# Weights of six stages loaded beside the norm ahead of them, x in four parts, the output by batch, and a zeroing moved into the first attention

## The chip, the cores and the metric

The kernel runs on one core of a Trainium2 chip. A core has five engines with a program each: TensorE (PE in the profile; PEld is its weight load), VectorE (DVE), ScalarE (ACT), GpSimd (POOL) and SyncE (SP), which here only issues DMAs. They meet by semaphores. The metric is device time in microseconds from the first instruction of a run to its last, as the median of the runs.

## The reference

A chain of eight residual layers over x, 8 batches of 512 tokens with 256 channels, in float32. `ctx` is a second sequence of the same shape.

```python
x = x + deformable_attention(layernorm(x), ctx, mask)        # L0x: 16 heads, 5 sampled points each
x = x + top1_experts(layernorm(x))                           # L0f: 14 experts, 256 -> 512 -> 256, gelu
x = x + attention(layernorm(x), ctx) @ Wo.T + bo             # L1x: 16 heads of 16
x = x + quantised_ffn(layernorm(x))                          # L1f: 256 -> 1024 -> 256, uint8 x int8
x = x + attention(layernorm(x), ctx) @ W_O                   # L2x: 16 heads of 64
x = x + channel_mix(layernorm(x))                            # L2f: r * (relu(k)**2 @ Wv)
x = x + masked_attention(layernorm(x), ctx) @ Wo.T + bo      # L3x: 16 heads of 16
x = x + causal_rope_attention(rmsnorm(x, g1)) @ w_o          # L3f, first half
x = x + top2_capacity_experts(rmsnorm(x, g2))                # L3f, second half: 8 experts
return x
```

## The kernel before

x stays in SBUF for the whole program (`x_res`, 128 partitions x 32 tiles x 256). Each layer is one stage or several, and each stage is a block: every engine has its own list of instructions, and `end_stage` closes it by clearing the stage's semaphores and a barrier of all engines. No instruction of a stage starts before the one ahead has ended on every engine. The stages stand in this order: load, then for each layer a norm and what follows it, then store. Within a stage, order is written out by hand, engine by engine, with semaphores between them. DMAs that SP issues go into one queue in the order of its list; GpSimd's go into another.

- `load_stage` brings x in with one DMA of 4 MB (line 81). SP then issues a DMA of 7.5 MB that writes zeros to `sorted_tokens` in HBM (line 85), the rows that the expert layers later sort tokens into. The block ends when x has landed. Only the expert layer waits for the zeros (`sorted_zeroed`).
- `norm_stage` goes through x in four groups of 8 tiles: DVE takes moments (`bn_stats`, line 149), DVE, ACT and GpSimd scale, TensorE transposes, ACT copies the result to `normed_T`. It touches only SBUF; SP has next to nothing to issue in it.
- Every other stage keeps its weights in tensors of its own. SP issues their loads as the first thing in the stage, and the engines wait for the semaphore `weights` or `loaded`.
- `deformable_stage` (L0x) goes through the batches, and in each through eight head pairs. For each head pair SP spreads rows of indices over the partitions (`index_all<-index_rows`, line 1459), about one head pair ahead, GpSimd gathers rows of a key-value table in HBM, DVE blends them. SP also writes that table for the next batch (`kv_table<-kv_rows`).
- `stacked_attention_stage` serves L1x, L3x and the attention of L3f. It splits q and k into three bfloat16 parts each, writes them to HBM (`write_parts`, line 2179), and reads them back stacked, so that one matmul covers all parts of a score. Rows of ones belong to those stacks; SP copies them in from `row_of_ones`, which DVE fills, and TensorE waits for them before its first projection, although only the scores read them:

```python
pe.wait_ge(weights, 16 * len(loads))
pe.wait_ge(prepared, 1)
pe.wait_ge(cleared, 6)
pe.wait_ge(ones_in, 64)
```

  SP waits for `ones_in` too, ahead of `write_parts`. `prepared` is set by DVE's first work on mask, biases and `future`; `cleared` by six fills.
- `wide_attention_stage` (L2x), `quantised_stage` (L1f) and `channel_mix_stage` (L2f) wait for all their weights at the head of the engine that starts: TensorE, DVE and DVE.
- `sparse_experts_stage` ends, in L3f, by gathering expert results tile by tile (GpSimd) and adding them to x (DVE, line 2970); `added` counts finished batches. `store_stage` then writes x out in one DMA of 4 MB (line 306).

Of the kernel before, what the change touches and what calls it, by code (L numbers as in the profile page):

```python
# [5 lines left out]
F32 = mybir.dt.float32  # L6
# [21 lines left out]
SLOTS0, SLOT_ROWS = 30, 30 * 2 * P  # L28
CAP = 320
# [3 lines left out]
class Core:  # L33


    def __init__(self, nc, ctx, dram):
# [18 lines left out]
        self.ctx_pending = False  # L55
        self.stage_sems = []

# [16 lines left out]
def load_stage(nc, C, with_ctx):  # L74

    zeros_made = C.sem("zeros_made")
    loaded, made, memset_done = C.sem("loaded"), C.sem("made"), C.sem("memset")
    with nc.Block() as block:
# [22 lines left out]
def norm_stage(nc, C, keep=None, gain=None, layer=True, src=None, rows=None):  # L101
# [10 lines left out]
    with ExitStack() as ctx:  # L112
# [23 lines left out]
        with nc.Block() as block:  # L136
            @block.sync
            def _(sp):
                if gain is not None:
                    sp.dma_start(gain_row[:], gain.partition_broadcast(P)).then_inc(gain_loaded, 16)  # L140
                if C.ctx_pending:
                    sp.wait_ge(C.ctx_loaded, 16)
                    C.ctx_pending = False

            @block.vector
            def _(dve):
                def moments(g):
                    for t in range(GT):
# [52 lines left out]
                for g in range(GROUPS):  # L201
                    moments(g)
                    if g:
# [3 lines left out]
                        elif g > 1:  # L207
                            scale(g - 2)
                invert(GROUPS - 1)
# [100 lines left out]
def wide_attention_stage(nc, C, w):  # L310
# [12 lines left out]
    with ExitStack() as ctx:  # L323
# [5 lines left out]

        W = {m: sb(f"w_{m}", [P, DK, H * HD]) for m in "qkv"}  # L330
        wo = sb("w_o", [P, G, D])
# [15 lines left out]
        weights, kv_staged, cleared = C.sem("weights"), C.sem("kv_staged"), C.sem("cleared")  # L347
# [39 lines left out]
        with nc.Block() as block:  # L387
            @block.sync
            def _(sp):
                for m in "qkv":  # L390
                    sp.dma_start(W[m][:], w[m].rearrange("(c p) n -> p c n", p=P)).then_inc(weights, 16)
                sp.dma_start(wo[:], w["o"].rearrange("(c p) n -> p c n", p=P)).then_inc(weights, 16)

# [363 lines left out]
def channel_mix_stage(nc, C, w):  # L757


    with ExitStack() as ctx:  # L760
        sb, psum = stage_tensors(nc, ctx, C.n)
        wr, wk, wv = (sb(n, [P, DK, D]) for n in ("w_r", "w_k", "w_v"))
        mu, rest = sb("mu", [P, 2, DK]), sb("one_less_mu", [P, 2, DK])
# [5 lines left out]
        weights, mixed_ready, k_ready = C.sem("weights"), C.sem("mixed_ready"), C.sem("k_ready")  # L769
        k_acted, out_ready, gate_ready, out_taken = C.sem("k_acted"), C.sem("out_ready"), C.sem("gate_ready"), C.sem("out_taken")  # L770

        with nc.Block() as block:
            @block.sync
            def _(sp):
                for to, of in ((wr, w["r"]), (wk, w["k"]), (wv, w["v"])):
                    sp.dma_start(to[:], of.rearrange("(c p) n -> p c n", p=P)).then_inc(weights, 16)
                sp.dma_start(mu[:], w["mu"]).then_inc(weights, 16)

# [269 lines left out]
def quantised_stage(nc, C, w):  # L1048
# [4 lines left out]
    with ExitStack() as ctx:  # L1053
        sb, psum = stage_tensors(nc, ctx, C.n)
        w1, w2 = sb("w1", [P, FK, D]), sb("w2", [P, DK, F])
# [4 lines left out]
        b1, b2 = sb("b1", [P, FK]), sb("b2", [P, DK])  # L1060
# [19 lines left out]
        loaded, w_ready, w_turned, w_copied = C.sem("loaded"), C.sem("w_ready"), C.sem("w_turned"), C.sem("w_copied")  # L1080
# [24 lines left out]
        with nc.Block() as block:  # L1105
            @block.sync
            def _(sp):
                sp.dma_start(w1[:], w["w1"].rearrange("(c p) d -> p c d", p=P)).then_inc(loaded, 16)
# [1997 lines left out]
```

## Time and profile before

| what | value |
|---|---|
| median of 3 runs | 6255.08 us (6253.72 to 6261.8) |
| the profiled execution | 6264.61 us, its span 6262.8 us |
| busy: TensorE | 4873.2 us, 78% of the span |
| busy: DVE | 3649.4 us, 58% |
| busy: ACT | 2149.0 us, 34% |
| busy: GpSimd | 1948.4 us, 31% |
| mean granted clock of TensorE | 0.888 |

The span runs from the first instruction to the last of one profiled execution; what lies around it is 1.8 us. Times in the trace are counted from the span's start. An instruction's idle time is that of its engine just before it, and the arrow names what ended it. SPq is SP's queue of instructions: its rows show when a DMA was issued, not when it landed. The granted clock is TensorE's, as a part of 2.4 GHz.

### The profile page before, as it was taken

What the parts mean: (1) busy time and instruction counts of PE and PEld (TensorE: products, weight loads), DVE (VectorE), ACT (ScalarE), POOL (GpSimd) and SP (SyncE); (2) the same over time, 40 slices, a digit from 0 to 9 for tenths busy, and PEclk for the clock granted to TensorE, in tenths of its full rate; (3) what the DMA queues carried; (4) which work ended last, traced back from release to release, by engine and by line L of the source; (5) the groups of instructions that cost most, each with busy time, mean ns of one, the idle gap of its engine ahead of it and who ended that gap; (6) DMA issues with size and microseconds to landing.
All of it is one profiled execution on the core that took longest, in us unless ns stands there. A gap on an engine that the chain in (4) does not pass through costs nothing. (4 is left out here: it accounts for less than half of the span.)

```text
span 6262.8 us, 85834 instructions
## 1 busy us (share of the span) xinstructions
PE 4873.2 (78%) x26576; PEld 2478.2 (40%) x26588; DVE 3649.4 (58%) x7125; ACT 2149.0 (34%) x3809; POOL 1948.4 (31%) x1730
## 2 busy tenths in 40 slices
PE   5888888864948998459999999976599958888323
PEld 3555555533733333234444444433233323444112
DVE  3877777861026665655666666665567745555602
ACT  2222222221325555233333333330365633444000
POOL 2666666643231110003334334330211101110044
PEclk7989899987978999779999999998799988999666
DMA  4333333322632221000000000000222212221035
GB/s 132 88 85 86 85 85 85 84 64 100 198 97 74 67 62 36 14 27 1 1 0 0 0 0 0 0 6 0 57 70 62 65 37 59 63 65 37 1 103 125
DMA packets 267557, 348.13 MB, mean 56 GB/s; under 512 B 109048, under 2 KB 192122, under 8 KB 262204
## 3 DMA queue, kind: packets, MB, share of 16 engines
q1 hardware_dynamic: 226620, 250.92, 14.6%
q0 software_dynamic: 40704, 94.24, 5.4%
q8 instruction: 130, 2.13, 0.1%
q14 instruction: 103, 0.84, 0.0%
HBM read 252.99 MB, written 90.70 MB: 55 GB/s over the span
## 5 line engine op out<-in xcount | busy, mean ns | idle before, releaser
L2658 DVE TENSOR_REDUCE neg_max<-ps_scores 128x1 f32<-128x512 f32 (+3 forms) x1536 | 916.5, 621 | 575.7 <-PE ps_scores L2304 313.3
L2528 ACT ACTIVATE exps<-ps_scores_T 128x512 f32<-128x512 f32 (+3 forms) x1536 | 797.9, 543 | 867.6 <-PE ps_scores_T L2319 502.6
L1519 POOL DMA_INDIRECT gathered<-kv_table,row_index x768 | 794.8, 1035 | 505.2 <-DVE sampled L1932 230.1
L2304 PE MATMUL ps_scores<-k_stack,q_stack 96*128 96x512 bf16 (+4 forms) x1536 | 570.9, 373 | 115.4 <-DVE neg_max L2658 88.8
L1712 PE MATMUL ps_picked<-ctx_T,kv_parts 128*64 128x512 bf16 x5376 | 613.7, 383 | 11.1 <-DVE ctx_T L1909 6.0
L699 DVE TENSOR_TENSOR exps<-ps_scores_T,max_spread 128x1024 f32<-128x1024 f32 x256 | 313.2, 1223 | 505.9 <-PE ps_scores_T L479 440.3
L2319 PE MATMUL ps_scores_T<-q_stack,k_stack 98*128 98x512 bf16 (+4 forms) x1536 | 555.0, 363 | 53.7 <-DMA q_stack<-max_parts 26.1
L1909 DVE TENSOR_SCALAR ctx_T<-index_all,key_numbers 128x1024 bf16<-128x1024 f16 x896 | 382.3, 489 | 199.3 <-PE ps_picked L1712 153.9
L619 ACT ACTIVATE exps<-exps 128x1024 f32<-128x1024 f32 x256 | 270.5, 1057 | 448.2 <-DVE exps L699 448.2
L1712 PEld LDWEIGHTS ps_picked<-ctx_T,kv_parts 128*64 128x64 bf16 x5376 | 294.4, 111 | 310.1 <-issue 45.0
L406 POOL TENSOR_TENSOR total<-total,exps 128x1024 f32<-128x1024 f32 x128 | 300.8, 2350 | 297.7 <-ACT exps L619 297.6
L2335 PE MATMUL ps_out<-exps,v 128*32 128x512 f32 (+3 forms) x3072 | 380.6, 568 | 1.7 <-ACT exps L2528 1.7
L2319 PEld LDWEIGHTS ps_scores_T<-q_stack,k_stack 98*128 98x128 bf16 (+1 forms) x1536 | 149.7, 98 | 513.0 <-ACT exps L2528 347.8
L2238 POOL TENSOR_TENSOR rest<-q_full,q_parts 128x512 f32<-128x512 f32 x48 | 55.4, 1154 | 896.1 <-ACTq L2509 603.7
L679 DVE TENSOR_REDUCE neg_max<-ps_scores 128x2 f32<-128x1024 f32 x256 | 310.8, 1214 | 32.7 <-PE ps_scores L458 32.7
L406 POOL TENSOR_TENSOR total<-exps 128x1024 f32<-128x1024 f32 x64 | 150.2, 2347 | 547.6 <-ACT exps L619 547.6
L479 PE MATMUL ps_scores_T<-q,k 64*128 64x512 f32 x1024 | 292.2, 638 | 0.6 <-DVE exps L699 0.6
L492 PE MATMUL ps_out<-exps,v 128*64 128x512 f32 x1024 | 277.1, 619 | 1.7 <-ACT exps L619 1.7
L2304 PEld LDWEIGHTS ps_scores<-k_stack,q_stack 96*128 96x128 bf16 (+1 forms) x1536 | 152.2, 99 | 314.4 <-DVE neg_max L2658 206.4
L458 PE MATMUL ps_scores<-k,q 64*128 64x512 f32 x1024 | 268.7, 595 | 3.8 <-DVE neg_max L679 3.1
L1574 ACT ACTIVATE picked<-ps_picked 128x512 f32<-128x512 f32 x224 | 133.2, 594 | 347.7 <-PE ps_picked L1712 245.7
L705 DVE RECIPROCAL recip<-recip 128x256 f32<-128x256 f32 x128 | 222.8, 1742 | 6.4 <-ACT recip L625 6.4
(451 smaller groups left out, 8096.5 us busy)
## 6 DMA issues: line engine op xcount, KB each, us to landing
index_all<-index_rows SPq DMA_DIRECT2D x224, 256.0 KB, 3.2
q_parts_dram<-q_parts SPq DMA_DIRECT2D x144, 128.0 KB
k_parts_dram<-k_parts SPq DMA_DIRECT2D x144, 128.0 KB
q_stack<-q_parts_dram SPq DMA_DIRECT2D x96, 192.0 KB
k_stack<-k_parts_dram SPq DMA_DIRECT2D x96, 192.0 KB
kv_table<-kv_rows SPq DMA_DIRECT2D x128, 128.0 KB
gathered<-kv_table,row_index POOLq DMA_INDIRECT x768, 2.6
q_stack<-q_parts_dram SPq DMA_DIRECT2D x96, 128.0 KB
```

Source lines behind the costliest of these rows:

```text
L406: nc.gpsimd.tensor_tensor(total[:], first[:], exps[i][:], ALU.add).then_inc(totalled, 1)
L479: ins = nc.tensor.matmul(ps_t[:, h * S:(h + 1) * S], k[u][own, i * P:(i + 1) * P], q[u][own, :], start=True, stop=True)
L679: nc.vector.tensor_reduce(neg_max[n[1] % 2][:, t * HG:(t + 1) * HG], ps_s[:].rearrange("p (h k) -> p h k", h=HG), AX_X, ALU.max, negate=Tr ...
L699: nc.vector.tensor_tensor(exps[i][:], ps_t[:].rearrange("p (h k) -> p h k", h=HG), max_spread[n[1] % 2][:], ALU.add).then_inc(shifted, 1)
L1519: nc.gpsimd.indirect_dma_start(got[x][:, t, n - pen[hp], h, :], None, table[u][hp // 2], bass.IndirectOffsetOnAxis(ap=row_idx[u][:, t, hp, ...
L1712: ins = nc.tensor.matmul(bank[h * CW:(h + 1) * CW, :], tab[:, c, 2 * hp + h, part, :], hot[:, n, c, h * S:(h + 1) * S], start=(c == 0 and ...
L1909: nc.vector.tensor_scalar(hot[:, n, c, :], idxb[n][:], of_chunk[:, c:c + 1], None, ALU.is_equal) \
L2304: ins = nc.tensor.matmul(ps_s[u % 2][:, :keys(t)], stack["q"][c][:MAX_ROW, hh, t * P:(t + 1) * P], stack["k"][c][:MAX_ROW, hh, :keys(t)], ...
L2319: ins = nc.tensor.matmul(ps_t[u % 2][:, q0:], stack["k"][c][:ROWS, hh, i * P:(i + 1) * P], stack["q"][c][:ROWS, hh, q0:], start=True, stop ...
L2335: ins = nc.tensor.matmul(ps_o[h * VW:(h + 1) * VW, q0:], v[c][:, i, (g % 2) * HQ + h, :], exps[i % 2][:, h, q0:], start=(i == 0), stop=(i ...
L2528: nc.scalar.activation(exps[i % 2][:, h, q0:], ps_t[u % 2][:, q0:], ACT.Exp).then_inc(exp_done, 1)
L2658: nc.vector.tensor_reduce(neg_max[ahead[1] % 2][:, u:u + 1], ps_s[u % 2][:, :keys(t)], AX_X, ALU.max, negate=True).then_inc(maxed, 1)
```

## The change

- x comes in as four DMAs of 1 MB with a semaphore each; the norm's DVE waits for quarter g ahead of the moments of group g. The load stage no longer waits for x.
- A stage's weights get tensors that are opened before the norm ahead of it (`load_early`), and SP issues their loads at the start of that norm. So it is for the three large weights of L0x and for all weights of L1x, L1f, L2x, L2f, L3x and the attention of L3f. The stages wait for the same number of arrivals as before, on a semaphore that outlives the norm.
- In the stacked attentions TensorE's waits for `cleared` and `ones_in` move from ahead of the first projections to ahead of the first scores.
- The zeroing of 7.5 MB leaves the load stage. SP issues it as six DMAs of 1.25 MB in batch 0 of the first attention, one at the end of each of the first six head pairs.
- The last expert stage writes x out by batch, eight DMAs of 512 KB, each after the batch's additions; `store_stage` is not called.

```diff
+    def load_early(self, ctx, loads):
+        self.n += 1
+        arrived = self.nc.alloc_semaphore(name=f"early_{self.n}")
+        tensors = {}
+        for name, shape, dt, of in loads:
+            tensors[name] = ctx.enter_context(self.nc.sbuf_tensor(f"{name}_early{self.n}", shape, dt))
+            to = tensors[name][:]
+            self.early.append((to if len(shape) < 3 else to[:, :, :of.shape[-1]], of, arrived))
+        return tensors, arrived
...
+def zero_sorted(sp, C, first, tiles):
+    return sp.dma_start(C.sorted[first * P:(first + tiles) * P, :].rearrange("(n p) d -> p n d", p=P),
+                        C.zeros[:].unsqueeze(1).broadcast_to([P, tiles, D])).then_inc(C.sorted_zeroed, 16)
...
 def load_stage
-            sp.dma_start(C.x[:], C.dram["x"].rearrange("b (t p) d -> p (b t) d", p=P)).then_inc(loaded, 16)
-            if with_ctx:
+            for g, done in enumerate(C.x_loaded):
+                sp.dma_start(C.x[:, g * 2 * QT:(g + 1) * 2 * QT, :],
+                             C.dram["x"][2 * g:2 * g + 2].rearrange("b (t p) d -> p (b t) d", p=P)).then_inc(done, 16)
+            if alone:
...
-            sp.wait_ge(zeros_made, 1)
-            sp.dma_start(C.sorted[:SLOT_ROWS, :].rearrange("(n p) d -> p n d", p=P),
-                         C.zeros[:].unsqueeze(1).broadcast_to([P, SLOT_ROWS // P, D])).then_inc(C.sorted_zeroed, 16)
-            sp.wait_ge(loaded, 32 if with_ctx else 16)
...
 norm_stage, sync
+                for to, of, arrived in C.early:
+                    sp.dma_start(to, of).then_inc(arrived, 16)
+                C.early = []
 norm_stage, vector
+                    if C.x_loaded:
+                        dve.wait_ge(C.x_loaded[g], 16)
...
 deformable_stage, sync, in batch(b, u), at the end of head pair hp
+                        if is_first(b) and hp < ZERO_PIECES:
+                            zero_sorted(sp, C, hp * SLOT_ROWS // P // ZERO_PIECES, SLOT_ROWS // P // ZERO_PIECES)
 deformable_stage, scalar, tensor and vector, at the head
+                pe.wait_ge(weights, 16 * len(tensors))
                 pe.wait_ge(loaded, 16 * len(loads))
...
 stacked_attention_stage, sync
-                for to, of in loads:
-                    sp.dma_start(to[:], of).then_inc(weights, 16)
                 sp.wait_ge(ones_made, 1)
 stacked_attention_stage, tensor
-                pe.wait_ge(weights, 16 * len(loads))
+                pe.wait_ge(weights, 16 * len(tensors))
                 pe.wait_ge(prepared, 1)
-                pe.wait_ge(cleared, 6)
-                pe.wait_ge(ones_in, 64)
...
                 values(0, 0, 0)
                 values(0, 0, 1)
+                pe.wait_ge(ones_in, 64)
+                pe.wait_ge(cleared, 6)
                 quad(None, (0, 0), None, None)
...
 sparse_experts_stage, sync, at the end
+                if out is not None:
+                    for b in range(B):
+                        sp.wait_ge(added, b + 1)
+                        sp.dma_start(out[b].rearrange("(t p) d -> p t d", p=P), C.x[:, b * QT:(b + 1) * QT, :]).then_inc(finished, 16)
+                    sp.wait_ge(finished, 16 * B)
 sparse_experts_stage, gpsimd
-                pool.wait_ge(C.sorted_zeroed, 16)
+                pool.wait_ge(C.sorted_zeroed, 16 * ZERO_PIECES)
```

On SP at the program's start, up to the first attention's loads, the order was as follows; a branch is the border between two stages' lists.

```order
L79 UNCONDITIONAL_BRANCH
L81 DMA x_res<-in_x 128x32x256
L85 DMA sorted_tokens<-zeros 128x60x256
L78 UNCONDITIONAL_BRANCH
L137 UNCONDITIONAL_BRANCH
L1438 UNCONDITIONAL_BRANCH
L1441 DMA w_kv<-in_L_wkv 128x2x512
L1441 DMA w_q_off<-in_L_wq 128x2x256
L1441 DMA w_o<-in_L_wo 128x2x256
L1441 DMA ctx_T<-in_L_woff 128x2x80
```

At the same place there stands now:

```order
L105 UNCONDITIONAL_BRANCH
L108 DMA x_res<-in_x 128x8x256 x4
L104 UNCONDITIONAL_BRANCH
L165 UNCONDITIONAL_BRANCH
L170 DMA w_kv_early<-in_L_wkv 128x2x512
L170 DMA w_q_off_early<-in_L_wq 128x2x256
L170 DMA w_o_early<-in_L_wo 128x2x256
L164 UNCONDITIONAL_BRANCH
L1473 UNCONDITIONAL_BRANCH
L1476 DMA ctx_T<-in_L_woff 128x2x80
```

The zeroing is gone, and the three weights moved across the border of the attention into the norm's list.

On SP in batch 0 of the first attention, from the load of the next batch's ctx on, the rows are now these (before, the same DMAs stood there without those of line 94; `index_all` are the spread indices, `kv_table` the table's writes for the next batch):

```order
L1479 DMA ctx_chunk<-in_ctx_T 128x2x512
L1494 DMA index_all_17<-index_rows 128x1024 x4
L94 DMA sorted_tokens<-zeros 128x10x256
L1494 DMA index_all_17<-index_rows 128x1024 x3
L94 DMA sorted_tokens<-zeros 128x10x256
L1494 DMA index_all_17<-index_rows 128x1024 x4
L1485 DMA kv_table_0<-kv_rows 128x4x64 x4
L94 DMA sorted_tokens<-zeros 128x10x256
L1494 DMA index_all_17<-index_rows 128x1024 x3
L1490 DMA index_rows<-n_chunk 64x512
L94 DMA sorted_tokens<-zeros 128x10x256
```

Each piece of the zeroing came to stand between the index loads of two head pairs.

On SP at the start of the first stacked attention (L1x), the weights' loads stood directly ahead of the copies of ones:

```order
L137 UNCONDITIONAL_BRANCH
L2153 UNCONDITIONAL_BRANCH
L2156 DMA w_q<-in_L_wq 128x2x256
L2156 DMA w_k<-in_L_wk 128x2x256
L2156 DMA w_v<-in_L_wv 128x2x256
L2156 DMA w_o<-in_L_wo 128x2x256
L2156 DMA b_q<-in_L_bq 128x2
L2156 DMA b_k<-in_L_bk 128x2
L2156 DMA b_v<-in_L_bv 128x256
L2156 DMA b_o<-in_L_bo 128x256
L2160 DMA q_stack_120<-row_of_ones 4x32x128 x2
L2160 DMA k_stack_120<-row_of_ones 4x32x128 x2
```

Now they stand in the list of the norm, and only the copies are left behind the border (line 2194's branch):

```order
L165 UNCONDITIONAL_BRANCH
L170 DMA w_q_early<-in_L_wq 128x2x256
L170 DMA w_k_early<-in_L_wk 128x2x256
L170 DMA w_v_early<-in_L_wv 128x2x256
L170 DMA w_o_early<-in_L_wo 128x2x256
...
L164 UNCONDITIONAL_BRANCH
L2194 UNCONDITIONAL_BRANCH
L2199 DMA q_stack_123<-row_of_ones 4x32x128 x2
L2199 DMA k_stack_123<-row_of_ones 4x32x128 x2
```

All eight loads moved up by a whole norm. It is the same in the other two stacked attentions, with 9 loads each, and in L1f, L2x and L2f with 4 each.

## Rows read from the trace of the kernel before

**Rows 1.** Timeline, program start: start, busy us, engine, line, operation, [idle<-releaser].

```profile
0.82 0.45 SPq L81 DMA_DIRECT2D x_res<-in_x  x1
...
15.99 2.71 DVE L149 BATCH_NORM_STATS2 stats<-x_res 128x6 f32<-128x256 f32 x8 [15.99 <-PEq L66]
...
19.34 2.67 DVE L149 BATCH_NORM_STATS2 stats<-x_res 128x6 f32<-128x256 f32 x8
...
42.48 0.40 SPq L1441 DMA_DIRECT2D w_kv<-in_L_wkv  x1
...
43.94 0.47 SPq L1441 DMA_DIRECT2D ctx_T<-in_L_woff  x1
```

**Rows 2.** DMA issues: engine, count, KB each, median us from issue to landing.

```profile
x_res<-in_x SPq DMA_DIRECT2D x1, 4096.0 KB, 14.3
ctx_chunk<-in_ctx_T SPq DMA_DIRECT2D x8, 512.0 KB, 3.7
```

**Rows 3.** Windows: stretch, length, busy PE PEld DVE ACT POOL, clock, DMA, GB/s; timeline.

```profile
2527.90:2536.30 8.40, 0.00 (x0) 0.00 (x0) 0.00 (x0) 0.00 (x0) 0.00 (x0) 0.51 0.72 250
2776.20:2790.60 14.40, 0.00 (x0) 0.00 (x1) 1.61 (x5) 0.00 (x0) 1.04 (x1) 0.53 0.81 292
4215.80:4220.60 4.80, 0.00 (x0) 0.00 (x0) 0.01 (x1) 1.28 (x1) 0.00 (x0) 0.69 0.56 164
...
2777.18 1.18 DVE L673 TENSOR_TENSOR chosen<-ident 40x1024 bf16<-40x1024 f32 x1
```

**Rows 4.** Timeline, start of the first stacked attention (L1x).

```profile
1846.21 0.39 SPq L2156 DMA_DIRECT2D w_q<-in_L_wq  x1
...
1853.27 0.17 DVE L2563 TENSOR_SCALAR b_q<-b_q 128x2 f32<-128x2 f32 x1 [12.75 <-DMA b_o<-in_L_bo]
...
1853.80 1.52 SPq L2160 DMA_DIRECT2D q_stack<-row_of_ones  x2
...
1862.99 3.35 PE L2273 MATMUL ps_proj<-normed_T,w_q 128*128 128x512 f32 x4 [19.09 <-DMA k_stack<-row_of_ones]
...
1874.48 0.57 SPq L2179 DMA_DIRECT2D k_parts_dram<-k_parts  x1
```

**Rows 5.** Timeline, starts of the masked (L3x) and rotary (L3f) stacked attention.

```profile
4418.07 0.37 SPq L2156 DMA_DIRECT2D w_q<-in_L_wq  x1
...
4424.85 2.28 DVE L2561 TENSOR_SCALAR mask_bias<-mask_in 1x4096 bf16<-1x4096 uint8 x1 [13.11 <-DMA mask_in<-in_mask]
...
4437.57 3.75 PE L2273 MATMUL ps_proj<-normed_T,w_q 128*128 128x512 f32 x4 [21.30 <-DMA k_stack<-row_of_ones]
...
5099.21 0.41 SPq L2156 DMA_DIRECT2D w_q<-in_L3f_q  x1
...
5109.10 0.29 DVE L2565 CAST future<-future 128x256 bf16<-128x256 f32 x1 [12.82 <-DMA future<-in_L3f_future]
...
5119.93 3.75 PE L2273 MATMUL ps_proj<-normed_T,w_q 128*128 128x512 f32 x4 [22.50 <-DMA k_stack<-row_of_ones]
```

**Rows 6.** Timeline of DVE and SP at the program's end.

```profile
6244.64 3.42 DVE L2970 SCALAR_TENSOR_TENSOR x_res<-result,gate,x_res 128x256 f32<-128x256 f32 x8 [6.88 <-DMA result<-expert_results,from_row]
...
6248.91 0.37 SPq L306 DMA_DIRECT2D out<-x_res  x1
```

**Rows 7.** Windows of two norms (columns as in rows 3).

```profile
16.00:42.40 26.40, 12.48 (x64) 11.33 (x64) 20.53 (x88) 16.30 (x25) 5.06 (x4) 0.94 0.77 272
1819.50:1846.20 26.70, 11.11 (x64) 9.93 (x64) 20.30 (x88) 16.21 (x25) 5.25 (x4) 0.71 0.00 0
```

**Rows 8.** Windows of L1x's first projections (columns as in rows 3).

```profile
1862.90:1866.00 3.10, 3.01 (x4) 1.43 (x5) 0.00 (x0) 0.00 (x0) 0.00 (x0) 0.53 0.00 0
1866.00:1872.00 6.00, 5.49 (x13) 1.98 (x11) 0.00 (x0) 2.53 (x4) 3.71 (x4) 1.00 0.01 3
```

**Rows 9.** The zeroing's issue; DVE's wait for index loads: us, times, longest.

```profile
sorted_tokens<-zeros SPq DMA_DIRECT2D x1, 7680.0 KB, 34.5
...
DVE ctx_T L1909 <- DMA index_all<-index_rows: 9.8, 1, 9.8
```

More of the change, by code:

```diff
@@ L328, in psum @@
             return ctx.enter_context(nc.psum_tensor(f"{name}_{uid}", [P, banks * 512], F32))
-        W = {m: sb(f"w_{m}", [P, DK, H * HD]) for m in "qkv"}
-        wo = sb("w_o", [P, G, D])
+        tensors, weights = early
+        W, wo = {m: tensors[f"w_{m}"] for m in "qkv"}, tensors["w_o"]
         kv_chunk = sb("kv_chunk", [P, DK, S])
@@ L1527, in _ @@
             def _(act):
+                act.wait_ge(weights, 16 * len(tensors))
                 act.wait_ge(loaded, 16 * len(loads))
@@ L2227, in _ @@
             def _(pool):
-                pool.wait_ge(weights, 16 * len(loads))
+                pool.wait_ge(weights, 16 * len(tensors))
                 def stage_kv(b):
@@ L2558, in _ @@
             def _(dve):
-                dve.wait_ge(weights, 16 * len(loads))
+                dve.wait_ge(weights, 16 * len(tensors))
                 if masked:
@@ L2683, in stacked_attention_stage, with sparse_experts_stage @@
     C.end_stage()
-def sparse_experts_stage(nc, C, weights, experts, share, func, R, SLOTS, picks, lower, normed, b2=None):
+def sparse_experts_stage(nc, C, weights, experts, share, func, R, SLOTS, picks, lower, normed, b2=None, out=None):
     E, FK = experts, FFN // P
@@ L2992, in cross @@
             w["mask"] = d["mask"]
-            stacked_attention_stage(nc, C, w, biased=True, **more)
+            with ExitStack() as held:
+                early = C.load_early(held, stacked_loads(w, biased=True, **more))
+                norm_stage(nc, C)
+                stacked_attention_stage(nc, C, early, biased=True, **more)
         def ffn0():
@@ L3016, in ffn3, with cross0, cross2 @@
                              capacity=CAP, add=y)
[L3017 removed]
+                sparse_experts_stage(nc, C, d["L3_experts"], E3, share3, ACT.Relu, 3, E3, 2, d["lower"], rows, out=d["out"])
+        def cross0():
+            w = {n: d[f"L0_{n}"] for n in ("wkv", "bkv", "wq", "bq", "bq_col", "woff", "boff", "shift", "wo", "bo", "mask")}
+            with ExitStack() as held:
+                early = C.load_early(held, deformable_loads(w))
+                norm_stage(nc, C)
+                deformable_stage(nc, C, w, early, PICKED)
+        def cross2():
+            with ExitStack() as held:
+                early = C.load_early(held, wide_loads({n: d[f"L2_w{n}"] for n in "qkvo"}))
+                norm_stage(nc, C)
+                wide_attention_stage(nc, C, early)
         load_stage(nc, C, stages is not None and "L0x" not in stages)
         steps = {
[L3021 to L3022 removed]
+            "L0x": cross0,
             "L0f": ffn0,
@@ L3032, in build @@
             steps[name]()
-        store_stage(nc, C)
+        if "L3f" not in (stages or steps):
+            store_stage(nc, C)
 def lay_out(a):
```

140 lines of the change are left out of this document (75 added, 65 removed).

## The prediction, made before the changed kernel ran

> **What bounds the kernel now.** I read the page's busy shares first: TensorE leads, and for most of the span the kernel is four long attentions and two expert layers, each paced by its own loop. Nothing in this change touches those loops except one batch of the first attention. So I read only the seams between stages, by timeline, and ask at each what ended last. The reader should see the same picture each time: the norm's last row, then the load issues on SP's queue, then every engine idle until a transfer lands. At the start, x (4 MB, issued at 0.82) lands 14.3 us later, and the first norm begins at 15.99 [rows 1, 2]. In three seams whole windows hold next to no work while DMA is 56 to 81% busy: 8.4 us before the quantised layer, 14.4 before the wide attention, 4.8 before the channel mix [rows 3]. In the three stacked attentions TensorE starts 16 to 21 us after the stage does [rows 4, 5]. The end is one 4 MB store: issued at 6248.91 in a span that ends at 6262.8 [rows 6].
>
> **x in four parts.** 512 KB takes 3.7 us from issue to landing and 4096 KB takes 14.3 [rows 2], so a megabyte more costs 10.6/3.5 = 3.0 us and the first megabyte lands after 3.7 + 1.5 = 5.2, at about 6.0. The later quarters are behind it on the same queue: 9.0, 12.0, 15.1. The norm starts at 6.1 in place of 15.99: **9.9 us**. It wants the second quarter 19.34 − 15.99 = 3.35 us after its start [rows 1], at 9.5, where 9.0 is close (bound: 1 us lost); a quarter of the norm takes 26.4/4 = 6.6 us [rows 7], more than the 3.0 between two landings, so the later ones come in time. The Trainium skill (DMA: Bandwidth & Descriptors, section "Anatomy of one DMA") fits a DMA's time as about 2.0 us plus bytes over 436 GB/s; an estimate from it is 4.4 us for the first megabyte, and the sum would be 0.8 us better. The same fit gives 11.6 us for 4 MB, where the trace has 14.3, so the rows decide.
>
> **First attention.** Its three large weights leave the queue, eight small loads stay. What remains is the issue of those eight: from 42.48 to 43.94 is saved [rows 1], **1.5 us** (bound below 0, if a landing and not the issue ends the wait). The weights now queue behind x and land near 18, far before that norm ends.
>
> **Quantised, wide, channel.** Weights land inside the norm, which is some 26.7 us long [rows 7]; the largest, 4 MB, needs 14.3. The quantised stage and the channel mix start with DVE's work on the weights, which then begins as soon as the stage does: their windows go whole, 8.4 and 4.8. In the wide attention TensorE waits for DVE too: its last fill ends at 2777.18 + 1.18 = 2778.36, and 2790.60 − 2778.36 = 12.2 of the 14.4 goes [rows 3]. Together **25.4 us** (bounds 24, if engines start half a microsecond after SP does, and 27.6, if that fill holds up nothing).
>
> **Stacked attentions.** Here the removed wait has a second one behind it. In the first of them weights land and DVE starts at 1853.27, makes a row of ones, SP issues its four copies from 1853.80, and TensorE, which waited for those copies, starts at 1862.99 [rows 4]. The change takes both waits from in front of the projections. They then need only DVE's preparation, 0.4 us after the stage start of 1846.2: TensorE at 1846.65, **16.3 us** earlier. What is late next? SP still waits for the ones before it writes q's and k's parts. It issues them at 1846.8 and, with the 9.2 us from 1853.80 to 1862.99, has them at 1856.0. k's parts came 1874.48 − 1862.99 = 11.5 us after TensorE's start, now at 1858.2. So the ones end 2.2 us before the parts that close the chain, room for the three short writes of q between them, and the whole 16.3 stands. In the other two DVE has work ahead of its ones that stays in front (mask, biases, casts). If the ones take their 9.2 us there too, they were issued at 4437.57 − 9.2 = 4428.4, 3.5 us after DVE's first row at 4424.85, and at 5119.93 − 9.2 = 5110.7, 1.6 us after 5109.10. So TensorE starts at 4418.1 + 3.5 = 4421.6 in place of 4437.57, **16.0**, and at 5099.2 + 1.6 = 5100.8 in place of 5119.93, **19.1** [rows 5]. Bound below for the three: only the weight wait, 7.0 + 6.7 + 9.9 = 23.6 of 51.4.
>
> **Clock.** TensorE's first projections run at a granted clock of 0.53, near the 1.2 GHz level, after 16.7 us without work; right behind they run at 1.00, the 2.4 GHz level [rows 4, 8]. Now they come under 3 us after the norm's transposes. If they found the upper level, the first four would take about half of their 3.35 us [rows 4]; over three stages, the third with eight, that is 6 us at most. The norms themselves stand at 0.71 on the mean [rows 7], so I take **2 us**, bounds 0 and 6.
>
> **Zeroing.** It is not removed: 7.5 MB moves from beside the first norm, where it cost nothing, into batch 0 of the first attention, six pieces on SP's queue, each behind the index loads of one head pair and ahead of those of the next. It landed 34.5 us after its issue, x 14.3 after about the same moment [rows 2, 9], so it drains in 20.7 us, 3.4 per piece. Queued behind a piece: index loads (DVE waits for these), table writes (GpSimd), and, on the engines but not in the queue, the gathers. Index loads are issued a whole head pair ahead, and in this stage DVE waits for one only once, 9.8 us at the very first unit [rows 9], before any piece. So the cover is that lead, and I take **1 us** lost; bounds 0 and 20.7 when the cover is gone.
>
> **Output by batch.** The last sum ends at 6248.06, and the store follows at 6248.91 after a stage change [rows 6]. Seven of eight stores now go out under the gathers of the following batches. The last is issued at about 6248.2, lands 3.7 later by the 512 KB row [rows 2], and a stage change of about 0.9 follows: 6252.8, **10.0 us** (bounds 8 and 11).
>
> **Sum.** 9.9 + 1.5 + 25.4 + 51.4 + 10.0 + 2 − 1 = 99.2 us. Against the profiled execution's own 6264.6 that gives 6165.4; the median of the runs is 9.5 us lower, 6255.1, and on that scale the time is **6156**.
>
> **Rivals.**
> *Zeroing is paid in full.* Six pieces at 3.4 us hold up batch 0 by 20.7 instead of 1: 6156 + 20 = 6176. For it: two queues share the same engines there, and GpSimd's gathers and the loads meet. Against it: the single wait of [rows 9]. The Trainium skill (same page, section "Queues, rings and completion order") speaks for this rival: a semaphore's write lands only after every earlier write from that DMA engine, across queues, so a gather behind a piece would be reported late too. No run so far shows this.
> *The ones still rule.* If SP's copies, and not the projections, set the pace of the three stacked stages, for instance because they land later when nothing paces them, only the weight waits go: 27.8 less, 6184. Against it is the margin of 2.2 us.
> *Slower: the loads hold up the norms.* The place is the seven norms that now run beside loads into SBUF; the price is the lengthening of each. It decides at 99/7 = 14.1 us per norm, 53% of 26.7. At twice the length the time is 6156 + 187 = 6343. Against it: the first norm ran with DMA at 77% busy for 26.4 us, another with DMA idle for 26.7 [rows 7]. That traffic read SBUF and did not write it, which is why this stays a rival.
> *The change does nothing*, its loads landing no earlier: it would need a wait ahead of them in SP's queue; in the order there is none, and it stays within the rest below.
>
> **Chances.** The forecast, 6142 to 6170, has 0.82; zeroing paid in full 0.08; the ones 0.06; slower 0.02; the rest, no change, 0.02. A measurement of this kernel can tell about 0.2%, 12.5 us, from no change. Faster therefore 0.96, same 0.02, slower 0.02. The range goes from 6140 (the clock's full 6 us, zeroing free, the wide attention's 2.2, and a few us of spread) to 6178, which takes in the zeroing.
>
> **What would show it.** In the changed profile: the first norm begins near 6; DVE starts the quantised layer 1 us, TensorE the wide attention 3 us after the norm ends; TensorE starts the stacked attentions 0.5, 3.5 and 1.6 us after their stages, and k's parts are written 12 us after the start; SP's ones land before that; the span ends under 5 us after the last sum; norms keep 26 to 27 us; the first batch of the first attention takes as long as before. The prediction is wrong where the norms stretch, where the first batch grows by more than 5 us, or where a stacked stage starts its projections early and its scores not.

## The result, and the profile after

The changed kernel takes 6165.5 us as the median of its runs (6157.7 to 6178.9), the kernel before beside it 6258.4: a ratio of 0.9852, 95% interval 0.983 to 0.9873, so 93 us less (79 to 106 by the interval). The forecast was 99 us less, 6156, counted from a median of 6255.1 for the kernel before. The profiled execution has a span of 6177.1 us, 85.7 less than that of before; two more profiles of the changed kernel have 6174.0 and 6171.5, a second one of the kernel before 6257.3.

The start, in the timeline after the change (columns as in [rows 1]):

```profile
0.82 6.03 SPq L108 DMA_DIRECT2D x_res<-in_x  x4
...
7.72 2.71 DVE L182 BATCH_NORM_STATS2 stats<-x_res 128x6 f32<-128x256 f32 x8 [7.72 <-PEq L80]
...
34.07 0.37 SPq L1476 DMA_DIRECT2D ctx_T<-in_L_woff  x1
...
38.02 0.18 DVE L1853 TENSOR_SCALAR ctx_T<-ctx_T 128x32 f32<-128x32 int32 x1 [9.03 <-DMA ctx_T<-in_L_shift]
```

The norm starts at 7.72 in place of 15.99, and not at 6.1. Its row names the border between the stages as the releaser (PEq), not x: SP's four issues take 6.03 us, to 6.85, and the border follows them. The first attention's own work starts 3.95 us after its first load is issued (38.02 − 34.07), where it was 6.68 before.

The three stages that wait for their weights, in the timeline:

```profile
2504.54 0.23 DVE L1153 CAST ident<-ident 128x128 bf16<-128x128 f32 x1 [6.01 <-PEq L80]
...
2744.06 1.18 DVE L705 TENSOR_TENSOR chosen<-ident 40x1024 bf16<-40x1024 f32 x1
...
2745.39 3.65 PE L469 MATMUL ps_mixed<-normed_T,w_q_early 128*128 128x512 f32 x4 [4.68 <-DVE chosen L705]
...
4170.48 0.17 DVE L813 TENSOR_SCALAR one_less_mu<-mu_early 128x4 f32<-128x4 f32 x1 [5.71 <-PEq L80]
```

DVE starts the quantised stage and the channel mix at the stage's start. In the wide attention the fill that TensorE waits for ends at 2745.24, and TensorE follows at 2745.39. From the start of the norm to these rows it is 27.25, 28.68 and 26.79 us, before it was 34.70, 41.70 and 31.59: 25.3 us, forecast 25.4.

The stacked attentions, in the timeline (L1x, then the first projection and the first scores of L3x):

```profile
1840.51 3.32 PE L2310 MATMUL ps_proj<-normed_T,w_q_early 128*128 128x512 f32 x4 [2.30 <-DVEq L2606]
...
1840.74 1.55 SPq L2199 DMA_DIRECT2D q_stack<-row_of_ones  x2
...
1847.38 1.16 POOL L2281 TENSOR_TENSOR q_parts<-rest,q_parts 128x512 bf16<-128x512 f32 x1
...
1849.45 1.87 SPq L2218 DMA_DIRECT2D q_parts_dram<-q_parts  x3
...
1851.98 1.80 SPq L2218 DMA_DIRECT2D k_parts_dram<-k_parts  x3
...
1868.80 1.01 PE L2341 MATMUL ps_scores<-k_stack,q_stack 96*128 96x512 bf16 x2 [7.45 <-DMA k_stack<-k_parts_dram]
...
4371.84 3.75 PE L2310 MATMUL ps_proj<-normed_T,w_q_early 128*128 128x512 f32 x4 [5.99 <-DVEq L2606]
...
4401.46 1.01 PE L2341 MATMUL ps_scores<-k_stack,q_stack 97*128 97x512 bf16 x2 [7.88 <-DMA k_stack<-mask_bias]
```

In L1x TensorE starts 0.3 us after the stage, SP issues the ones beside it, and k's parts are written 11.5 us later, as they were in [rows 4]. SP could have written q's parts when GpSimd's row ended at 1848.54 and did so at 1849.45: 0.9 us in which it waited for the ones. Those came 8.7 us after their issue and 2.5 ahead of k's parts, which the scores need anyway. The first projections still run mostly at the lower level of the granted clock, 1.2 GHz (3.32 and 3.75 us for the first four, as in [rows 4, 5]).

The end, in the timeline of SP and of the last gather and additions (the row of the eight stores runs from the first one's issue to the last one's):

```profile
6098.26 75.24 SPq L2799 DMA_DIRECT2D out<-x_res  x8
...
6164.45 0.95 POOL L2844 DMA_INDIRECT result<-expert_results,from_row  x1 [0.30 <-issue]
6169.69 3.42 DVE L3014 SCALAR_TENSOR_TENSOR x_res<-result,gate,x_res 128x256 f32<-128x256 f32 x8 [6.82 <-DMA result<-expert_results,from_row]
```

The last additions end at 6173.11, and the span 3.99 us later, where it was 14.7. But they begin 5.24 us after the last gather's issue, in [rows 6] 3.65 after that of the kernel before (6240.99).

The zeroing's first piece is issued at 130.07. DVE's waits for index loads in the whole first attention, in the view of waits (us, times, longest):

```profile
DVE ctx_T L1949 <- DMA index_all<-index_rows: 9.7, 1, 9.7
```

There is still one such wait, at the first unit. DVE's rows that open a batch, in the timeline:

```profile
64.22 0.39 DVE L1902 TENSOR_SCALAR whole<-share,inv_length 128x320 f32<-128x320 f32 x1 [14.63 <-ACT share L1598]
...
155.42 0.39 DVE L1902 TENSOR_SCALAR whole<-share,inv_length 128x320 f32<-128x320 f32 x1
...
296.14 0.58 DVE L1902 TENSOR_SCALAR whole<-share,inv_length 128x320 f32<-128x320 f32 x1 [0.33 <-issue]
```

The two intervals, in which all six pieces lie, are 91.20 and 140.72 us. Before, the same rows began at 75.47, 166.63 and 307.19, and the intervals were 91.16 and 140.56.

### The profile page after: what moved, and what is told of

The parts are those of the page before. It is cut to its first block and busy times, and to the rows that moved or that the text cites. A ratio compares the mean times of both kernels' runs of the same rounds, so it can differ in the third digit from the quotient of the medians.

```text
span 6177.1 us, 85869 instructions
## 1 busy us (share of the span) xinstructions
PE 4875.7 (79%) x26588; PEld 2475.3 (40%) x26588; DVE 3651.1 (59%) x7125; ACT 2148.2 (35%) x3809; POOL 1948.9 (32%) x1730
```

## The experiments

**The changed kernel and the kernel before, profiled again.** Between the two first profiles the masked attention's loop, from the first row maximum to the next norm, grew from 598.6 to 606.3 us, though no edit touches it. Two profiles more tell whether the change did it.

> The changed kernel once more. The masked attention (L3x), from its first scores to the next norm, took 599.2 us at a granted clock of 0.97 before and 606.9 at 0.95 after the change, in a stretch whose instructions the change leaves alone. Theory 'the clock of the run': length times clock stays near 576 to 582, and the length itself comes out anew, anywhere from 590 to 610. Rival 'the change slows the loop' (another place of its tensors in SBUF, say): 606 to 608 at 0.95 again. Time 6157 to 6179 either way.

> The kernel before, profiled once more, for the stretches that no edit touches. L3x from its first row maximum to the next norm took 598.6 us before and 606.3, 609.4, 604.5, 603.8 and 608.8 in the changed kernel and its four variants. Theory 'the clock of the run': before falls anywhere from 596 to 610 too, and its length goes with the granted clock of the stretch. Rival 'the change slows this loop by 5 to 10 us': 598 to 599 again. The gathers at the end take 87.0 us from the first to the last sum's end again, if it is the stores that lengthened them to 91.2.

The median of the changed kernel was 6166.8 us, the one time of the kernel before 6259.0. The windows of the two loops L1x and L3x (columns as in [rows 3]), first of the kernel before:

```profile
1891.82:2501.60 609.78, 554.60 (x2751) 209.87 (x2750) 404.58 (x720) 344.89 (x617) 88.99 (x91) 0.95 0.24 59
4466.23:5064.85 598.62, 542.73 (x2751) 208.15 (x2750) 404.16 (x720) 344.61 (x617) 89.02 (x91) 0.97 0.24 60
```

of its second profile:

```profile
1893.83:2492.06 598.23, 542.37 (x2751) 208.36 (x2750) 404.45 (x719) 344.77 (x617) 89.18 (x91) 0.97 0.24 60
4453.13:5059.04 605.91, 550.08 (x2751) 208.71 (x2750) 404.61 (x719) 344.87 (x617) 89.23 (x91) 0.95 0.24 59
```

of the changed kernel:

```profile
1869.42:2477.29 607.87, 552.08 (x2751) 210.00 (x2750) 404.74 (x720) 344.92 (x617) 88.99 (x91) 0.95 0.24 59
4402.09:5008.34 606.25, 550.81 (x2751) 211.09 (x2750) 404.41 (x720) 344.78 (x617) 89.03 (x91) 0.95 0.24 59
```

The loop takes from 598 us at a clock of 0.97 to 610 at 0.95, in both kernels and in either place: the kernel before had the long one in L1x, and in its second profile in L3x; the changed kernel's second profile has 599.1 in L1x and 609.4 in L3x, a third 608.3 and, in between, 601.8 at 0.96. Length times clock stays between 576 and 581 in all of them, so the change does not add work to the loop, and that part of the rival falls. Whether it shifts the clock that L3x draws is not shown: its 598.6 is met in none of the eleven profiles with the change (601.8 to 609.4), but the kernel before has only two. So 8 us of difference between two profiles can be the draw of one loop, and the terms are better read seam by seam than from the totals.

**The ones ahead of the projections again.**

```diff
                 pe.wait_ge(prepared, 1)
+                pe.wait_ge(cleared, 6)
+                pe.wait_ge(ones_in, 64)
...
                 values(0, 0, 1)
-                pe.wait_ge(ones_in, 64)
-                pe.wait_ge(cleared, 6)
```

> TensorE's waits for the ones and the fills stand ahead of the first projections again; the weights stay early. Theory of the forecast (the ones run beside the projections): the first projection of L1x starts 9.7 us after the stage in place of 0.4, k's first parts are written 9.3 us later, the same in L3x and L3f; 28 us slower than the changed kernel, 6193. Rival 'the ones still rule' (they hold up the scores wherever the wait stands): the first scores come as late as in the changed kernel, 6165.

6198.9 us, ratio to the kernel before 0.9911 (0.989 to 0.9933); the changed kernel beside it has 6166.8. In the timeline of L1x:

```profile
1832.13 1.54 SPq L2199 DMA_DIRECT2D q_stack<-row_of_ones  x2
...
1840.99 3.75 PE L2312 MATMUL ps_proj<-normed_T,w_q_early 128*128 128x512 f32 x4 [11.42 <-DMA k_stack<-row_of_ones]
```

TensorE waits for the ones again and starts 8.9 us after their issue. From the start of the norm to the first scores it is 64.5, 69.6 and 79.0 us in L1x, L3x and L3f, in the changed kernel 56.1, 60.6 and 71.0: 25.4 us together, 28 expected. The ones did rule as long as the projections stood behind them, and do not in the changed kernel; the move alone gives half of what the stacked stages won.

**All early loads back in their stages.** The loads of `C.early` are issued at the head of SP's list in each stage, the rest stays.

```diff
 norm_stage, sync
-                for to, of, arrived in C.early:
-                    sp.dma_start(to, of).then_inc(arrived, 16)
-                C.early = []
...
 each of the stages, sync
+                C.issue_early(sp)
```

> All seven sets of early loads are issued by SP at the start of their own stage again; the ones stay behind the projections, x, zeroing and output as in the changed kernel. Theory: each stage waits for its weights again, 8.4 (quantised), 12.2 (wide), 4.8 (channel), 7.0, 6.7 and 9.9 (stacked) and 2.7 (first attention): 51.7 us slower, 6217, and the norms stay at the length that they have in the changed kernel. Rival 'the loads hold up the norms': the norms get shorter without them, by x each, and the loss is 51.7 less 7 x.

6226.4 us, ratio 0.9957 (0.994 to 0.9974): 60 us slower than the changed kernel by the medians. The wide attention, in the timeline:

```profile
2747.20 0.38 SPq L74 DMA_DIRECT2D w_q_early<-in_L_wq  x1
...
2761.25 3.78 PE L475 MATMUL ps_mixed<-normed_T,w_q_early 128*128 128x512 f32 x4 [16.36 <-DMA w_o_early<-in_L_wo]
```

It starts 14 us after the first issue again. From the norm's start to the first row that waits, the losses are 2.7 us (first attention, from its stage's start), 7.4 (quantised), 11.3 (wide), 4.9 (channel), and 6.8, 7.7 and 9.0 (stacked): 50 us, 51.7 expected. The other 10 us of the medians are found at no seam; the profiled execution, the fastest of its six, is only 38 to 44 us longer than those of the changed kernel. The seven norms with loads beside them take 197.0, 196.9 and 197.6 us together in three profiles of the changed kernel (from DVE's first row to the next stage's first); without the loads it is 195.2 here and 195.7 and 193.7 in the two profiles of before. That is 1 to 4 us more for all seven, and not 99, and these profiles do not set it apart from their spread: the other variants with early loads have 194.8 to 197.3. The slower rival falls.

**The zeroing back at the load.** One DMA of 7.5 MB behind the four quarters of x, none in the first attention.

```diff
 load_stage, sync
+            sp.wait_ge(zeros_made, 1)
+            zero_sorted(sp, C, 0, SLOT_ROWS // P)
 deformable_stage, sync
-                        if is_first(b) and hp < ZERO_PIECES:
-                            zero_sorted(sp, C, hp * SLOT_ROWS // P // ZERO_PIECES, SLOT_ROWS // P // ZERO_PIECES)
```

> The zeroing back in the load stage as one DMA of 7.5 MB behind the four quarters of x, none in the first attention. Theory 'the six pieces are hidden': batch 0 to 1 of the first attention stays at 140.7 us (from DVE's first row of one to that of the other), so nothing is won there; but the early weights now queue behind the zeroing and land at about 15 + 21 + 3 = 39, and the eight small loads behind them, so DVE's first row of the attention comes at 41 to 43 in place of 38.0: 3 to 5 us slower than the changed kernel. Rival 'the zeroing is paid in full': batch 0 gets shorter by up to 20 us, 6150.

6180.6 us, ratio 0.987 (0.9848 to 0.9892). Its start, in the timeline:

```profile
6.79 2.87 SPq L94 DMA_DIRECT2D sorted_tokens<-zeros  x1
10.48 20.62 SPq L170 DMA_DIRECT2D w_kv_early<-in_L_wkv  x1
...
10.52 2.71 DVE L182 BATCH_NORM_STATS2 stats<-x_res 128x6 f32<-128x256 f32 x8 [10.52 <-PEq L80]
...
42.20 0.18 DVE L1851 TENSOR_SCALAR ctx_T<-ctx_T 128x32 f32<-128x32 int32 x1 [10.52 <-DMA ctx_T<-in_L_shift]
```

Two things come late: the norm (10.52), since SP issues the zeroing for 2.87 us before the stage can end, and the attention's first row (42.20, 4.2 us behind the changed kernel). SP then needs 20.62 us for the issue of the first weight, which stands behind the zeroing. The batches win nothing back: the two intervals above are 232.5 us together, 231.9 in the changed kernel and 231.7 before. At the seams both halves of the expectation hold, and the rival, 20 us paid in batch 0, falls. The median is 12 to 15 us above those of the changed kernel, which did not run beside this one; the seams explain 4 of them.

**The output in one store again.**

```diff
-                sparse_experts_stage(nc, C, d["L3_experts"], E3, share3, ACT.Relu, 3, E3, 2, d["lower"], rows, out=d["out"])
+                sparse_experts_stage(nc, C, d["L3_experts"], E3, share3, ACT.Relu, 3, E3, 2, d["lower"], rows)
...
-        if "L3f" not in (stages or steps):
-            store_stage(nc, C)
+        store_stage(nc, C)
```

> The output goes out in one DMA of 4 MB in a stage of its own again. Theory 'the stores hold up the gathers': the gathers take 87.0 us again in place of 91.2 (first gather to the last sum's end), and the tail behind it 14.7 in place of 4.0: 6.5 us slower than the changed kernel. Rival 'the gathers vary by themselves': 91 again, 10.7 us slower.

6179.8 us, ratio 0.9878 (0.9861 to 0.9895). The end in the timeline:

```profile
6159.83 3.42 DVE L3014 SCALAR_TENSOR_TENSOR x_res<-result,gate,x_res 128x256 f32<-128x256 f32 x8 [6.84 <-DMA result<-expert_results,from_row]
```

From the last additions' end (6163.25) to the end of the span (6178.0) it is 14.75 us, and the gathers, from the first one's issue to that end, take 87.2: 6.8 us longer in all than the changed kernel, with its 91.2 and 4.0. The median is 11 to 14 us longer, again without the changed kernel beside it.

**Only the last batch's store.** The stores of the seven other batches are left out.

```diff
-                    for b in range(B):
+                    for b in range(B - 1, B):
```

> Only the last batch is stored; the stores of the seven others are left out, and with them that part of the output. Theory 'the stores hold up the gathers': gathers 87.0 us, tail 4.0, so the last stage is 4.2 us shorter than in the changed kernel. Rival 'the gathers vary by themselves, or wait for something else': 91, and nothing is won.

One profile, 6158.8 us. The end in the timeline:

```profile
6149.32 3.42 DVE L3014 SCALAR_TENSOR_TENSOR x_res<-result,gate,x_res 128x256 f32<-128x256 f32 x8 [7.06 <-DMA result<-expert_results,from_row]
```

The gathers take 87.5 us (6065.25 to 6152.74) with the same short tail, 3.9. With the stores of all batches beside them two profiles of the changed kernel give 91.2 and 91.0 and the kernel with the zeroing at the load 90.9; without them two of before and these two give 87.0 to 87.6. So the stores cost the gathers 3.7 us.

**Three result buffers in the last stage.** It asks how they cost it: through GpSimd, which waits for a free buffer, or in the landings.

```diff
+        DEEP = 3 if out is not None else 2
-        result = [sb(f"result{u}", [P, QT, picks, D]) for u in range(2)]
+        result = [sb(f"result{u}", [P, QT, picks, D]) for u in range(DEEP)]
...
-                    u = b % 2
-                    if b >= 2:
-                        pool.wait_ge(added, b - 1)
+                    u = b % DEEP
+                    if b >= DEEP:
+                        pool.wait_ge(added, b - DEEP + 1)
```

> The changed kernel with three buffers of gathered results in the last stage in place of two. The gathers take 91.2 and 90.9 us with the stores beside them, 87.0 to 87.6 without; GpSimd waited twice for DVE's additions there, 1.19 and 1.59 us, and the last additions began 5.24 us after the last gather's issue in place of 3.65. Theory 'the gathers land late behind the stores, and the two buffers pass this on to GpSimd': without those two waits the gathers take 88.4, 2.8 less, and the last landing stays late. Rival 'the stores slow the gathers themselves, buffers or not': 91 again.

One profile, 6171.8 us. The last gather and additions in the timeline:

```profile
6154.95 0.95 POOL L2845 DMA_INDIRECT result<-expert_results,from_row  x1 [0.30 <-issue]
...
6162.59 3.42 DVE L3015 SCALAR_TENSOR_TENSOR x_res<-result,gate,x_res 128x256 f32<-128x256 f32 x8 [5.83 <-DMA result<-expert_results,from_row]
```

GpSimd no longer waits for DVE, its 64 gathers go out in 80.0 us as before the change (79.9), and nothing is won: 91.1 us, since the last additions begin 7.64 us after the last gather's issue in place of 3.65. My theory falls: it is the landings that are late, and buffers only move where that shows. Why they are late, the DMA view of the same stretches tells (queue of GpSimd's DMAs: packets, MB, share of the 16 DMA engines' time; then median us from issue to landing), first of the kernel before, then of the changed kernel:

```profile
q0 software_dynamic: 3072, 8.39, 60.6%
result<-expert_results,from_row POOLq DMA_INDIRECT x64, 3.8
```

```profile
q0 software_dynamic: 3072, 8.39, 68.6%
result<-expert_results,from_row POOLq DMA_INDIRECT x64, 5.7
```

The stretches are 87.0 and 91.2 us long. The same packets of the same bytes take 19% more of the engines' time beside the stores, and with three buffers 75.1% of 91.1 us, with a median landing of 7.0. The last packet of gathered data ends 3.3, 4.9 and 7.3 us after the last issue, and DVE begins 0.3 us behind it each time. So it is the data that comes later.

**Only the first quarter of x in the load stage.**

```diff
+                if g == 0:
+                    sp.dma_start(to, of).then_inc(done, 16)
+                else:
+                    C.early.insert(g - 1, (to, of, done))
```

> Only the first quarter of x is issued in the load stage, the other three at the start of the first norm. Theory 'SP's issue holds the border' (the four issues took 6.03 us on SP, the norm began at 7.72, right behind them): the norm begins when the first quarter lands, 6.1 or a little before, 1.6 us earlier. Rival 'the landing holds it' (a quarter lands at about 7.7): the norm begins at 7.7 as in the changed kernel. If the second quarter now comes late, DVE waits ahead of the second group of moments, and the 1.6 us are lost there.

6173.0 us, ratio 0.9873 (0.9849 to 0.9896), not told apart from the changed kernel. The start in the timeline:

```profile
0.82 0.45 SPq L110 DMA_DIRECT2D x_res<-in_x  x1
...
2.67 4.81 SPq L173 DMA_DIRECT2D x_res<-in_x  x3
...
6.93 2.71 DVE L185 BATCH_NORM_STATS2 stats<-x_res 128x6 f32<-128x256 f32 x8 [6.93 <-DMA x_res<-in_x]
```

SP issues one quarter in 0.45 us, the norm's stage opens at 2.67, and now DVE does wait for the landing: 6.93, that is 6.1 us after the issue and not 5.2. Both were there: the issue held the norm to 7.7, the landing would have held it to 6.9. So 0.8 us was to be had, and not 1.6. The median, 6 us above that of the changed kernel beside it, shows none of it.

**What the runs point to, together.** The quarters as above; the eight small loads of the first attention and the routers' loads issued in the norms ahead of them; the wide attention's wait for the fills moved behind its first projections; three result buffers, which won nothing. It ran beside the changed kernel on one chip.

```diff
 wide_attention_stage, tensor
                 pe.wait_ge(weights, 64)
-                pe.wait_ge(cleared, 3)
...
                     if what == "turn":
+                        pe.wait_ge(cleared, 3)
                         turn_max((0, 0))
...
 ffn0 and ffn3
+                    early = C.load_early(held, router_loads(dict(router=d["L0_router"], first=d["first0"]), E0))
                     norm_stage(nc, C, rows=rows)
...
 cross0
+                deformable_small_loads(nc, C, w)
```

> The changed kernel beside the next one on the same chip: 6155 to 6180, ratio 0.985.

> What the other runs point to, on top of the changed kernel: quarters two to four of x issued in the norm (0.8 us, as measured), the eight small loads of the first attention beside the first norm too (its first row came 3.9 us after the stage's start: 3 to 3.9), the routers' loads beside their norms (TensorE's first matmul came 3.4 and 3.8 us after the stage's start: 2.5 each, since GpSimd's clearing of 0.95 us and the barrier stay), the wide attention's wait for DVE's fills behind its first projections (2.3), three result buffers (2.8). Sum 14 us: 6152 where the changed kernel has 6166. Rival 'other waits stand right behind' (the ctx load, the key-value copy of the wide attention, the clock at half speed): half of that, 6159.

6156.0 us, ratio 0.9842 (0.9826 to 0.9858), where the changed kernel beside it has 6168.7 and 0.9852 (0.9834 to 0.9869). The intervals overlap, so the 12.7 us are not proved by the totals; the seams show them, in the timeline (the first norm, the first attention's start, the first router, the wide attention):

```profile
6.38 2.71 DVE L185 BATCH_NORM_STATS2 stats<-x_res 128x6 f32<-128x256 f32 x8 [6.38 <-DMA x_res<-in_x]
...
34.38 0.40 SPq L1492 DMA_DIRECT2D ctx_chunk<-in_ctx_T  x1
...
34.51 0.47 DVE L1866 TENSOR_SCALAR ctx_T<-ctx_T 128x32 f32<-128x32 int32 x1 [6.17 <-PEq L80]
...
1383.87 0.95 POOL L938 MEMSET logits_T<- 128x1024 f32 x1 [6.54 <-POOLq L80]
...
1384.25 2.42 PE L959 MATMUL ps_logits<-normed_T,w_router_early 128*14 x4 [2.84 <-PEq L80]
...
2728.41 1.04 POOL L432 COPY kv_chunk<-ctx_T 128x1024 f32<-128x1024 f32 x1 [5.46 <-SPq L428]
2728.42 1.96 PE L471 MATMUL ps_mixed<-normed_T,w_q_early 128*128 128x512 f32 x4 [2.33 <-PEq L80]
```

The first attention works at once when its stage starts (34.51; 38.02 in the changed kernel), the router's first matmul follows GpSimd's first row by 0.4 us in place of 3.5, the other router's likewise (0.4 in place of 4.2), and in the wide attention TensorE starts with the stage, 2.4 us earlier. That is 3.5 + 3.1 + 3.8 + 2.4 = 12.8 us, with 1.3 us of the earlier norm in the first term. How much of a seam's gain reaches the end is not shown: the row that opens batch 0 of the first attention comes at 60.98, in the three profiles of the changed kernel at 64.22, 66.21 and 62.19.

## Why the prediction was right, and which terms were off

The time lies in the range and 9 us above the forecast; 3 of the 9 are the kernel before, whose median beside it is 6258.4. By the seams of the first profiles before and after:

| term | forecast | measured | from |
|---|---|---|---|
| x in four parts | 9.9 | 8.3 | norm at 15.99, then 7.72 |
| first attention's loads | 1.5 | 2.7 | 6.68 to the first row, then 3.95 |
| quantised, wide, channel | 25.4 | 25.3 | rows above |
| stacked attentions | 51.4 | 48.5 | norm to first scores, 15.5 + 14.7 + 18.3 |
| output by batch | 10.0 | 6.5 | tail 14.7 to 4.0, gathers 87.0 to 91.2 |
| clock | 2 | 0 | beyond the stacked terms; first projections 3.32 and 3.75 us again |
| zeroing | −1 | −0.2 | two intervals, 231.7 to 231.9 |
| sum | 99.2 | 91.1 | |

The measured sum agrees with the 93 us of the medians; the profiles' own 85.7 has the draw of the loops in it as well.

**Held.** The seams carry nearly all of it: what was idle beside a transfer went, whole. The ones, which now land beside the projections, were ready 2.5 us ahead of k's parts (2.2 forecast), and the run with the waits put back shows that the change needed both halves. The zeroing is hidden, as the single wait of [rows 9] suggested. The rivals on the zeroing, on the ones and on stretched norms all fell; the last has at most 1 to 4 us for seven norms, which the forecast took as nothing. The misses lie mostly on one side, and the range was wide enough for them; only x (8.9 with a late second quarter) and the output (8) came out under the bounds of their own terms.

**Mis-sized: "the norm starts at 6.1".** Two steps failed. The quarter is used 6.1 us after its issue (5.6 in the last kernel; in the changed kernel it landed after 5.9), not the 5.2 interpolated between 512 KB and 4 MB; and SP's issue of four such DMAs, which I had costed at nothing, takes 6.03 us and holds the stage's border until 6.85, since the norm cannot open before SP has done with the load stage. The trace of the kernel before had the sign of it, a DMA whose issue right behind x takes SP 7.99 us:

```profile
1.32 7.99 SPq L85 DMA_DIRECT2D sorted_tokens<-zeros  x1
```

The Trainium skill's fit (DMA: Bandwidth & Descriptors, section "Anatomy of one DMA"), which that section gives for DMAs issued by GpSimd, makes an estimate of 4.4 for this load of SP's, further off.

**Mis-sized: the first attention's loads,** 2.7 in place of 1.5. The forecast counted only the issues that went away. The last small load also lands sooner: DVE starts 2.5 us after its issue before the change (46.68 to 49.16) and 1.3 after it (36.71 to 38.02).

**Mis-sized: "seven of eight stores go out under the gathers".** They do, and the tail is even 0.7 us better than forecast, but the gathers land late for it, 3.7 to 4.2 us in all, and the 6.5 left is under the term's own bound of 8. I had given the gathers as the cover and not asked what the cover loses. The Trainium skill's rule on completion order (same page, section "Queues, rings and completion order") speaks of a completion that waits for earlier writes of the same DMA engine; late landings at an unchanged pace of issue would fit it. The packets do not need it: the gathers' own data takes longer on the engines and ends later, as the DMA view above shows, so two streams that share the engines' throughput are enough. No run here shows a completion held back behind data that had landed.

**Mis-sized: the stacked stages,** by 3 us. TensorE starts 15.6, 16.3 and 18.6 us earlier by the norm's start, 50.5 in all, 0.9 short of the forecast. From TensorE's start to the first scores L3x then takes 29.6 us where it took 28.0, and L1x and L3f less than 0.4 more. Half a microsecond of that lies between k's first write and the first read back (4.7 against 4.1), one behind it (13.0 against 12.1). With the waits put back these two are 4.7 and 12.6, so the ones beside the projections explain half a microsecond at most; what the rest is stays open.

**Mis-sized: the clock term, and a wait behind it that the forecast did not see.** I reasoned that TensorE would come to the projections under 3 us after the norm's transposes and might find the upper level, 2.4 GHz. (The idle time given there, 16.7 us, counts from the stage's start; TensorE's own is 19.09 in [rows 4].) In L1x it found it in part. The windows of the norm's end and of the projections, in the first profile after the change (columns as in [rows 3]):

```profile
1837.50:1841.00 3.50, 1.20 (x7) 0.77 (x6) 0.57 (x3) 1.60 (x2) 0.74 (x1) 0.99 0.02 5
1841.00:1844.40 3.40, 3.40 (x5) 1.35 (x4) 1.04 (x6) 0.46 (x1) 0.29 (x1) 0.50 0.13 13
```

The norm ends at the upper level, the projections start in it at 1840.51, and half a microsecond later it falls: 3.32 us, as before. In L3x and L3f they take 3.75 us in all three profiles, at 0.50. In the third profile of the changed kernel the first four of L1x do take less:

```profile
1834.35 2.38 PE L2310 MATMUL ps_proj<-normed_T,w_q_early 128*128 128x512 f32 x4 [2.81 <-DVEq L2606]
```

That wins nothing: the first scores come 28.4 us after this row, 28.3 in the first profile. GpSimd has q's parts ready at 1841.42, but SP writes them at 1843.29, 8.9 us after the first projection as in the first profile, since it waits for the ones, which again take 8.7 us from their issue. k's parts leave 0.6 us sooner (10.9 against 11.5) and are read back no sooner (15.7 in both). That it is the ones that hold these back too is argued, not shown. In the wide attention of the last kernel, where no ones stand behind it, the first four take 1.96 us, 2.33 us after the norm, in place of 3.65.

## What to carry to other kernels

Where each stage is closed by a barrier of all engines, look for the loads that it starts with: where they are what the stage waits for they cost a whole transfer each, and moving seven sets of them into the norms ahead cost 1 to 4 us at most. Behind each wait that goes, look for the next (here the ones, the fills, the small loads), and move it in the same edit. Price the cover as well as what is hidden under it: a DMA's issue can hold its queue's engine and so the stage's border, and a store under a run of gathers makes the gathers land later.

## What the hardware showed that I had not expected

Issue on SP is not free of what lies in the queue. A load is issued in 0.2 to 0.5 us here when little is queued, the first quarter of x too, but four 1 MB quarters back to back took 6.03 us, and the first weight's load behind 7.5 MB of zeroing took 20.62. And the granted clock of one and the same loop comes out between 0.97 and 0.95 from execution to execution, 598 to 610 us, up to 12 us for one loop, where the runs of the changed kernel spread by 21 and several terms above are smaller.
